# Second attention layer: key states unpadded, summed in turns with the value states, multiplied in 64x64 tiles

## What was changed

The key states lose their zero blocks: the two heads' 64x64 states lie one above the other in 64 columns, and one instruction sums both. The three key sums are placed in turns with the three value sums, and all six behind the wait for the value-state products. The products with the key state use only the 64 partitions of their head. TensorE's wait for the key states moves from `ok_before` to ahead of the last chunk of `ok_within`. In the pair that leads into the next batch, `ok_before` moves ahead of the first projection.

```diff
-        state_k = view(3 * 128, "p (c m) -> p c m", c=3)
+        state_k = view(3 * 64, "p (c m) -> p c m", c=3)
...
                 dve.wait_ge(sk_done, it + 1)
-                for c in range(3):
-                    for h in range(2):
-                        m = slice(h * 64, (h + 1) * 64)
-                        step = ps[m, bank + 1, c * 64:(c + 1) * 64]
-                        if c == 0:
-                            nc.vector.tensor_copy(state_k[m, 0, m], step).then_inc(statek_ready, 1)
-                        else:
-                            dve.wait_ge(statek_ready, it * 6 + (2 * c + h - 1))
-                            nc.vector.tensor_tensor(state_k[m, c, m], step, state_k[m, c - 1, m],
-                                                    ALU.add).then_inc(statek_ready, 1)
                 dve.wait_ge(dv_done, it + 1)
                 for c in range(3):
+                    step = ps[:, bank + 1, c * 64:(c + 1) * 64]
+                    if c == 0:
+                        nc.vector.tensor_copy(state_k[:, 0, :], step).then_inc(statek_ready, 1)
+                    else:
+                        dve.wait_ge(statek_ready, it * 3 + c)
+                        nc.vector.tensor_tensor(state_k[:, c, :], step, state_k[:, c - 1, :],
+                                                ALU.add).then_inc(statek_ready, 1)
                     if c == 0:
                         nc.vector.tensor_copy(state_v[:, 0, :], ps[:, bank, 0:128]).then_inc(statev_ready, 1)
                     else:
...
-            nc.vector.memset(state_k, 0.0)
...
             def ok_within(it, j):
                 for c in range(NCH):
+                    if c == NCH - 1:
+                        pe.wait_ge(statek_ready, it * 3 + 3)
                     for h in range(2):
...
             def ok_before(it, j):
-                pe.wait_ge(statek_ready, it * 6 + 6)
...
-                        last = nc.tensor.matmul(ps[m, 4 - 2 * j, w], state_k[:, c - 1, m], q_[j][:, w],
+                        last = nc.tensor.matmul(ps[m, 4 - 2 * j, w], state_k[m, c - 1, :], q_[j][m, w],
...
                     ok_within(it, j)
+                    ok_before(it, j)
                     xt_kept(next_b)
                     nxt[0]()
-                    ok_before(it, j)
```

## The program it belongs to

```python
def step_k(hk, x):
    q_t, k_t, p_t, g_t = x
    hk = hk * g_t[:, :, None, :] + k_t[..., None] * p_t[:, :, None, :]
    return (hk, jnp.einsum('bhk,bhkm->bhm', q_t, hk))
_, okT = jax.lax.scan(step_k, hk0, (qT, kT, pT, gT))
pvT = jax.nn.softmax(okT, axis=-1)
def step_v(hv, x):
    pv_t, v_t, p_t, g_t = x
    hv = hv * g_t[..., None] + p_t[..., None] * v_t[:, :, None, :]
    return (hv, jnp.einsum('bhm,bhmv->bhv', pv_t, hv))
_, ovT = jax.lax.scan(step_v, hv0, (pvT, vT, pT, gT))
```

## Baseline

| | |
|---|---|
| time, median of 3 runs | 1247.86 us (1245.26 to 1250.13) |
| profiled execution, its own time | 1245.12 us |
| its span | 1243.3 us |
| TensorE matmul busy | 1100.4 us (89%) |
| VectorE busy | 903.2 us (73%) |
| ScalarE busy | 556.4 us (45%) |
| mean granted TensorE clock | 0.964 |

### One profiled run, no edit

How to read it: one execution, slowest core, us unless ns; L and a number is a source line. 1 busy time by engine, 2 the same in 40 slices (tenths; PEclk the granted TensorE clock), 3 DMA queues, 4 the chain that set the end, 5 groups by cost and what they waited for, 6 DMA issues and landing times.

```text
span 1243.3 us, 23480 instructions
## 1 busy us (share of the span) xinstructions
PE 1100.4 (89%) x8763; PEld 696.7 (56%) x8776; DVE 903.2 (73%) x1762; ACT 556.4 (45%) x1369; POOL 88.3 (7%) x61
## 2 busy tenths in 40 slices
PE   5767988875689999999999999999999997979997
PEld 3522233332356666856666856666866666736664
DVE  3875567778679898479898479888488988275544
ACT  3766887864234444134444134444134443133332
POOL 1100000000130101000101000100000010000000
PEclk9879999897799999999999999999999998999999
DMA  2401001010200000000000000000000003000000
GB/s 67 192 34 64 1 31 59 19 60 0 85 1 1 0 0 18 2 2 1 0 0 17 2 2 1 0 0 1 2 1 2 0 0 123 1 17 1 34 34 35
DMA packets 7410, 28.26 MB, mean 23 GB/s; under 512 B 1585, under 2 KB 2097, under 8 KB 6449
## 3 DMA queue, kind: packets, MB, share of 16 engines
q1 hardware_dynamic: 7344, 27.35, 6.0%
HBM read 21.05 MB, written 2.10 MB: 19 GB/s over the span
## 4 chain that ended last, share of the span: by engine, by line
issue 78%; PE 9%; DVE 8%; ACT 2%; POOL 1%; DMA 1%; POOLq 0%; DVEq 0%; ACTq 0%; SPq 0%
PE ps L1206 2%; ACT region_b_sb L432 2%; PE ps L1196 2%; PE ps L1263 1%; DVE region_b_sb L746 1%; PE ps L1230 1%; PE ps L1246 1%; DVE region_a_sb L771 1%; DMA region_b_sb<-in_w_out 1%; DVE region_b_sb L764 1%; DVE x_sb L256 1%; DVE bn_sb L240 1%; PE ps L1214 1%; DVE region_b_sb L766 1%; POOL ln_rstd_sb L233 0%
## 5 line engine op out<-in xcount | busy, mean ns | idle before, releaser
L1381 PE MATMUL ps<-region_a_sb 128*128 (+1 forms) x768 | 183.9, 382 | 21.3 <-DVE region_b_sb L878 19.8
L1366 PE MATMUL ps<-region_a_sb 128*128 128x512 f16 x576 | 136.2, 382 | 8.7 <-issue 3.3
L432 ACT ACTIVATE region_b_sb<-ps 128x1024 f32<-128x1024 f32 x128 | 123.2, 1027 | 28.6 <-PE ps L1196 28.5
L1381 PEld LDWEIGHTS ps<-region_a_sb 128*128 128x128 f16 x768 | 71.6, 98 | 100.4 <-issue 19.7
L513 ACT ACTIVATE region_b_sb<-ps 128x256 f32<-128x256 f32 x128 | 48.6, 380 | 132.9 <-PE ps L1381 132.9
L905 DVE RECIPROCAL region_b_sb<-region_b_sb 128x512 f32<-128x512 f32 x32 | 107.1, 3346 | 0.0
L373 POOL TENSOR_TENSOR region_b_sb<-region_b_sb,half_sb 128x8 f32<-128x8 f32 x32 | 52.4, 1638 | 591.0 <-DVE region_b_sb L910 591.0
L1366 PEld LDWEIGHTS ps<-region_a_sb 128*128 (+1 forms) x576 | 53.8, 98 | 69.4 <-issue 11.8
L1623 PE MATMUL ps<-region_b_sb,region_a_sb 128*128 128x512 f16 x384 | 85.4, 384 | 4.9 <-DVE region_b_sb L1115 4.8
L1546 PE MATMUL ps<-w_out_sb,region_b_sb 128*128 128x256 f16 x768 | 85.1, 273 | 0.0
L537 ACT ACTIVATE region_a_sb<-ps 128x128 f32<-128x128 f32 x256 | 66.6, 292 | 33.7 <-PE ps L1536 33.7
(11 more groups left out here) (169 smaller groups left out, 2037.6 us busy)
## 6 DMA issues: line engine op xcount, KB each, us to landing
w_out_sb<-in_w_all SPq DMA_DIRECT2D x16, 448.0 KB, 4.0
xs_sb<-x_sb SPq DMA_DIRECT2D x8, 512.0 KB, 3.7
region_b_sb<-in_w_ff SPq DMA_DIRECT2D x3, 1024.0 KB, 4.9
region_b_sb<-in_x_t SPq DMA_DIRECT2D x4, 512.0 KB, 3.5
x_sb<-in_x SPq DMA_DIRECT2D x1, 2048.0 KB, 7.7
region_b_sb<-in_w_out SPq DMA_DIRECT2D x1, 2048.0 KB, 8.6
region_a_sb<-in_w_ug SPq DMA_DIRECT2D x1, 2048.0 KB, 8.0
out_x<-x_sb SPq DMA_DIRECT2D x4, 512.0 KB, 2.6
```

The source lines that it names most:

```text
L432: nc.scalar.activation(probs[:, s % 4], ps[:, 2 * (s % 2):2 * (s % 2) + 2, :], ACT.Exp).then_inc(exp_done, 1)
L1366: last = nc.tensor.matmul(ps[:, bank, :], columns_of(w, k, p, n * 128, 128), xp[:, k, :], start=(i == 0), stop=(i == len(products) - 1))
L1381: last = nc.tensor.matmul(ps[:, c % 2, :], xp[:, k, c * TOK:(c + 1) * TOK], columns_of(w, k, p, QKS, VG), start=(i == 0), stop=(i == len(p ...
```

## A guess before measuring

TensorE's one stop, before the next pair's first value product, was taken as set by VectorE's run to the clip. Middle pairs 4 us and crossings 2 us were given as 5 us over 1247.86: 1252.5 us, 1245 to 1259 in 8 of 10.

## Measured

Slower: a run takes 1.3% more time than it did.

The changed kernel takes 1262.08 us (median of 4 runs, 1261.76 to 1265.03) against 1247.22 us for the kernel before: a ratio of 1.0127, with a 95% interval of 1.011 to 1.0143. It is slower by about 15 us.

What follows compares the result with a forecast made beforehand.

Steps and rivals of the forecast that it cites:

- Start of the sums: VectorE, middle pair: first sum waits for the value-state products, ending at 819.76 instead of about 819.11; 0.65 us of saving goes.
- Pace of the sums: VectorE, middle pair: six sums at 0.25 us (key) and 0.31 us (value) take about 1.65 us, saving 0.8 us.
- the normalisation starts 0.15 us later than 822.05, and clip and values follow it.: VectorE, middle pair: normalised scores, clip and values all start 0.15 us later; 25 middle pairs, 4 us.
- the forecast's own end of the scores: TensorE, middle pair: stands still from about 820.4 for the third key sum at 821.12, so scores end near 822.2.
- Tiles of 64x64: TensorE, products with the key state: 64x64 tiles win nothing, since two column halves already ran at once.
- The wait ahead of the last chunk: TensorE, middle pair: two withheld products and six of state remain after the third key sum, eight at 0.13 us.
- Crossings: Three pairs leading into the next batch: a projection no longer fills TensorE's wait, some 0.6 us each, 2 us.
- First pairs: First pair of each batch: about even.
- the removed clearing: The clearing dropped by the change: one instruction, no time given.
- The strongest way to the other side: VectorE overlaps instructions: key sums out by 820.75, scores by 821.9, about 1243 us; faster by over 0.5% had 0.17.

## Review

### Why the prediction was wrong

The forecast was 1252.5 us, with a range of 1245 to 1259; measured were 1262.08 us against 1247.22.

**The main cause.** The change puts the key sums, for which TensorE waits, behind the value-state products and in turns with the value sums, while TensorE's own wait for them moves forward, ahead of the last chunk of products, and in the pairs that lead into the next batch (the crossings) loses the projection that filled it. A middle pair takes 20.29 us instead of 19.94, and three crossings take 6.6 us more in all. With the key sums alone put back in front of the wait for the value-state products, a middle pair took 19.67 us and the kernel 1241.1 us, faster than before by a ratio of 0.9951 (0.993 to 0.9973). With the projection alone put back into the wait at the crossings, it took 1253.78 us. With both it took 1236.85 us.

**Start of the sums.** It was said that the first sum would start 0.65 us later. Counted from the start of the pair's key-state products, it started 1.34 us into the pair instead of 0.61, so 0.73 us later. Right.

**Pace of the sums.** The estimate took 0.25 us for a key sum and 0.31 for a value sum from the rows of before, so that the third key sum would end 2.58 us into the pair. It ended at 2.22, so the sums were less late than forecast; the loss is larger in spite of this. After the change an instruction began 0.13 to 0.20 us after the one ahead of it. In the kernel before, two copies with no wait between them, in turn on the upper and lower half of the partitions, took 0.47 us together, 0.25 us from start to start, at 0.22 us each: the second began only when the first was over. The Trainium skill, "VectorE: DVE Perf Modes", section "Two Vector instructions with no wait between them", says that an instruction whose input or output starts in another quadrant of partitions than the last one in the same memory waits until all earlier ones have finished; the trace agrees, 0.25 us between halves against 0.14 from the first whole copy (0.23 us long) to the next. The value sums of before were whole, but each waited for its neighbour, and they began 0.33 us apart; in turns with key sums that wait is hidden.

**The step that failed: "the normalisation starts 0.15 us later than 822.05, and clip and values follow it."** The clip does not follow the normalisation alone. It also needs the projection that stands behind the scores in TensorE's queue. The start of the normalised scores moved by only 0.06 us, but the projection moved by 0.48 us (from 2.97 to 3.45 us into the pair). Before, the clip began 0.19 us after the end of the projection, when VectorE had done its other work; after, it stands 0.18 us and begins 0.04 us behind the projection. So it begins 0.33 us later (4.96 instead of 4.63 us into the pair), and the pair is 0.345 us longer, where 0.15 was said. Over 24 intervals that is 8.3 us for the 4 us forecast. In all eight kernels that were run a middle pair took 15.3 us more than the time to its clip, and in all but the kernel before the clip began 0.03 to 0.05 us behind the projection. With the forecast's own end of the scores, 3.66 us into the pair, a projection of 1.47 us would have ended at about 5.1, well behind the old clip.

**Tiles of 64x64.** It was said that they win nothing, and that holds: the six products with the key state took 0.80 us where before they took 0.81. But they cost something that the sum had left out. With 128x64 products in the changed kernel (each then adding up both heads, so that the scores are other numbers) a pair took 20.14 us instead of 20.29. The Trainium skill, "TensorEngine Tiling (Array Packing)", section "Tiling Modes", says that a change of tiling mode drains TensorE; the trace agrees with a cost, 0.37 us instead of 0.27 for the two products ahead of the turn from 128x64 to 64x64 and 0.80 instead of 0.75 for the six behind it.

**The wait ahead of the last chunk.** The forecast counted two products withheld by TensorE's wait, at 0.13 us each. With the wait back behind that chunk, on top of the 128x64 form, the pair fell from 20.14 to 19.92 us, 0.22 us. Right in mechanism and size.

**Crossings.** This is the second step that was mis-sized. The forecast was that TensorE's wait there, no longer filled by a projection, costs 0.6 us each, 2 us in all; measured were 2.74, 2.77 and 1.07. The 0.6 is about the wait that was forecast for a middle pair. In a crossing VectorE's sums begin 3.3 us into the pair, behind a small instruction that waits for ScalarE, and TensorE stood for 2.36 us. The sums were not late there by the change: the third key sum ended 4.18 us into the pair, before the change 4.79. The order of TensorE's work alone opens the wait. The third crossing, 1.07, shows the unfilled wait alone. In the other two the granted clock behind the wait was 0.70 instead of 1.00 on average, and 18 projection records took 5.75 us instead of 4.06. The forecast had no term for that. With the wait filled, the crossings took 21.75 to 21.87 us and the granted clock was 1.00 in all three.

**First pairs, the removed clearing, the sum.** The first pairs of a batch were even, as said: -0.1 us over four. What the clearing gave was not measured by itself. The forecast's own terms, 25 x 0.15 and 3 x 0.6, come to 5.6 us, which it gave as 5.

**The strongest way to the other side.** It was that VectorE overlaps the instructions and the kernel gets faster, at 1243 us. The overlap came, but the third key sum still ended at 2.22 us into the pair instead of 2.10, since the later start ate it. With the key sums started early, without turns, the kernel took 1241.1 us; that this is near the 1243 is chance, since there the key sums began 0.26 us apart and did not overlap.

### What to carry to other kernels

When an instruction that another engine waits for moves, follow not just the result it feeds but the whole queue behind the wait: whatever stands there moves too, and each later consumer has its own slack, which the trace of before shows. Put the sums that another engine waits for first, and place a wait as late in the waiting engine's order as its data allows, or leave independent work to fill it. A saving in busy time (31 us of VectorE here) is worth nothing until the place where it is saved is the last to arrive.

### What the runs showed that was not expected

TensorE's clock: of twelve crossings with an unfilled wait of 2.1 to 2.5 us (four kernels, three each), five had a stretch at the lower level, 1.2 GHz, behind the wait (a mean granted clock of 0.93 over the crossing, 1.00 in the others), which made them about 1.6 to 1.8 us longer than the others of the same kernel (24.68 against 22.9, 24.42 against 22.68). Of twelve with the wait filled by a projection, none was lengthened so, and the granted clock was 1.00 in all. The same program had it in one crossing and not in the next, so whether one hole of this length is answered by the lower clock is not settled by what ran here.

Changing the tile form between the two heads of a chunk cost 0.35 us on TensorE (1.16 instead of 0.81 us for six products), while the same change between two chunks cost 0.15 us. The first number also holds products that lost their partner in the other half of the array: the records of the six products begin at eight different times instead of six, 0.11 us apart where nothing turns. That is about 0.22 us, an estimate from these records, and leaves about 0.13 us for the change of form, near the 0.15.
